# One projection for queries and keys, with the rotary swap done by VectorE's reading

**Profiler page.** The page is one execution under the profiler, slowest core; times in us unless marked ns, Lnnn a source line. Parts: engine busy times, 40 slices in busy tenths (PEclk is TensorE's granted clock), DMA queues, the critical chain, the costliest instruction groups (busy, mean ns, idle before and its releaser), DMA issues.

```text
span 547.5 us, 8901 instructions
## 1 busy us (share of the span) xinstructions
PE 492.9 (90%) x3498; PEld 300.9 (55%) x3498; DVE 395.3 (72%) x751; ACT 267.5 (49%) x498; POOL 204.2 (37%) x151
## 2 busy tenths in 40 slices
PE   4588569838999999999999999999999999999996
PEld 0325346525565656565656565656565757575552
DVE  0378485399898888888888898988888886663510
ACT  2321124313464646565656464646464656564663
POOL 1010100246646464645455554546464644110100
PEclk9997959967999999999999999999999999999999
DMA  8795001010111111111102020202020001000010
GB/s 301 230 414 172 1 1 60 1 61 0 61 20 56 25 48 33 39 42 25 55 15 67 8 73 3 78 1 80 1 80 1 20 1 20 2 20 1 20 20 19
DMA packets 26325, 29.77 MB, mean 54 GB/s; under 512 B 22284, under 2 KB 22540, under 8 KB 25644
## 3 DMA queue, kind: packets, MB, share of 16 engines
q1 hardware_dynamic: 25852, 28.78, 16.9%
q10 hardware_dynamic: 432, 0.43, 0.2%
HBM read 24.41 MB, written 4.79 MB: 53 GB/s over the span
## 4 chain that ended last, share of the span: by engine, by line
PE 40%; DVE 35%; POOL 14%; issue 8%; ACT 1%; DMA 1%; POOLq 0%; DVEq 0%; ACTq 0%
DVE prod L865 9%; PE yb L641 9%; POOL st L265 7%; POOL h L273 7%; PE zb L623 6%; PE zb L624 5%; DVE ztok L845 4%; DVE f_t L884 3%; PE mb L604 3%; DVE km L891 3%; PE mb L481 2%; PE mb L498 2%; PE mb L684 2%; PE zb L684 2%; DVE qr L901 2%
## 5 line engine op out<-in xcount | busy, mean ns | idle before, releaser
L273 POOL TENSOR_TENSOR h<-h,prod 128x512 f32<-128x512 f32 x91 | 125.1, 1375 | 104.1 <-DVE prod L865 96.4
L362 ACT ACTIVATE hid<-zb 128x512 f32<-128x512 f32 (+1 forms) x264 | 136.8, 591 | 44.9 <-PE zb L624 44.9
L641 PE MATMUL yb<-hid,w_t 128*64 128x512 f32 (+1 forms) x528 | 131.2, 603 | 0.0
L623 PE MATMUL zb<-f_t,w_hi 128*128 128x512 f32 (+1 forms) x264 | 114.1, 433 | 0.9 <-ACT hid L362 0.9
L265 POOL TENSOR_TENSOR st<-st,neghalf 128x8 f32<-128x8 f32 (+1 forms) x34 | 53.6, 1579 | 162.7 <-DVE st L839 162.7
L624 PE MATMUL zb<-f_t,w_lo 128*128 128x512 f32 (+1 forms) x264 | 104.0, 394 | 0.0
L865 DVE TENSOR_TENSOR prod<-xt,wd 128x768 f32<-128x768 f32 x96 | 91.1, 993 | 0.0
L623 PEld LDWEIGHTS zb<-f_t,w_hi 128*128 128x128 f32 x264 | 50.0, 189 | 29.8 <-ACT hid L362 16.0
L641 PEld LDWEIGHTS yb<-hid,w_t 128*64 128x64 f32 x528 | 31.7, 137 | 44.1 <-issue 29.9
L624 PEld LDWEIGHTS zb<-f_t,w_lo 128*128 128x128 f32 x264 | 50.4, 191 | 6.1 <-issue 0.2
L498 PE MATMUL mb<-body_t,z_t 64*128 64x128 f32 x516 | 43.3, 310 | 3.0 <-DVE qm L891 1.5
(11 more groups left out here) (123 smaller groups left out, 657.3 us busy)
## 6 DMA issues: line engine op xcount, KB each, us to landing
xt<-xs SPq DMA_DIRECT2D x16, 792.0 KB, 4.3
out<-o_t SPq DMA_DIRECT2D x32, 128.0 KB
ximg<-x SPq DMA_DIRECT2D x2, 1024.0 KB, 7.4
ximg<-x SPq DMA_DIRECT2D x1, 2048.0 KB, 8.7
tabq_t<-tabq SPq DMA_DIRECT2D x1, 1792.0 KB, 13.9
tabk_t<-tabk SPq DMA_DIRECT2D x1, 1792.0 KB, 17.6
wd<-wdd SPq DMA_DIRECT2D x8, 144.0 KB, 3.1
wdd<-wsb SPq DMA_DIRECT2D x4, 144.0 KB
```

What stands on the lines that cost most here:

```text
L273: pool.tensor_tensor(acc, prod[:, 0] if a == 1 else acc, prod[:, a], ALU.add).then_inc(pool_sum, 1)
L362: act.activation(hid[:, s % 8, 0:w], zb[hidden(f, s) % 3][:, 0:w], ACT.Gelu).then_inc(hid_sb, 1)
L623: pe.matmul(z[:, 0:w], w1_hi[:, we], f1_t[f % 2][:, cols], start=True, stop=False)
L641: last = pe.matmul(y[D * b:D * b + D, 0:w], w2_t[:, e * D:e * D + D], hid[:, (nb * e + b) % 8, 0:w], start=False, stop=e == E - 1)
```

**Timings so far.**

| | before |
|---|---|
| median of 3 runs | 547.0 us |
| the profiled execution: its own time / span | 549.41 us / 547.5 us |
| TensorE (PE) busy | 492.9 us, 90% |
| VectorE (DVE) busy | 395.3 us, 72% |
| ScalarE (ACT) busy | 267.5 us, 49% |
| GpSimd (POOL) busy | 204.2 us, 37% |
| chain that ended last, shares by engine | PE 40%, DVE 35%, POOL 14% |

**Computes.**

```python
# per image: x (4097, 64)
z = layernorm(h)
Q = xpos_rope(z @ W_Q); K = xpos_rope(z @ W_K, downscale=True); V = z @ W_V
h = h + (einsum('bnd,bmd->bnm', Q, K) * D) @ V          # D: causal, 0.96875**(n-m)
# rope: r1 = (x1*cos - x2*sin)*scale ; r2 = (x1*sin + x2*cos)*scale, neighbours x1, x2
z = layernorm(h)
mask = two best experts of z @ Wg + bg
y = gelu(z @ W1[e] + b1[e]) @ W2[e] + b2[e]             # for all e
h = h + sum over e of mask[e] * y[e]
```

**Patch.** One product of 128 columns makes queries and keys side by side. VectorE multiplies the result by a cosine table and then, reading PSUM with neighbours exchanged (step -1 over pairs), by a sine table; two folds make keys and queries. For the class token the rotation is a copy. The two products with the experts' second bias become one, by a wider transposed gate row. In the attention output all products with the scores go ahead of the wait for the state. Keys are transposed before queries. The places of the other instructions in the queues stay.

```diff
-            def q_mm(t):
-                pe.wait_ge(z_sb, t + 1)
-                pe.wait_ge(h2_done, t)
-                qk_mm(t, 0).then_inc(q_ps, 1)
-            def k_mm(t):
-                pe.wait_ge(q_mul, t + 1)
-                qk_mm(t, P).then_inc(k_ps, 1)
+            def qk_mm(t):
+                pe.wait_ge(z_sb, t + 1)
+                pe.wait_ge(h2_done, t)
                 for c in range(chunks(t)):
                     cols = slice(c * C, c * C + C)
                     for b in range(batches(t)):
                         half = slice(D * b, D * b + D)
+                        last = pe.matmul(mb[:, b, cols], z_t[half, cols], qk_t[half, :], start=True, stop=True)
+                last.then_inc(qk_ps, 1)
...
+            def spin(t):
+                if t == 0:
+                    return
+                dve.wait_ge(qk_ps, t + 1)
+                lo = place(t) * NT
+                ps = mb[:, 0:2, :]
+                dve.tensor_tensor(cosm[:, :, :, :].rearrange("p b c k -> p b (c k)"), ps,
+                                  cos_t[:, lo:lo + NT].unsqueeze(1).broadcast_to([P, 2, NT]), ALU.mult).then_inc(cos_mul, 1)
+                swapped = bass.AP(ps.tensor, ps.offset + 1, [ps.ap[0], [NT, 2], [2, NT // 2], [-1, 2]])
+                sines = sin_t[:, lo:lo + NT].rearrange("p (k r) -> p k r", r=2)
+                dve.tensor_tensor(sinm[:, :, :, :].rearrange("p b c (k r) -> p b (c k) r", r=2), swapped,
+                                  sines.unsqueeze(1).broadcast_to([P, 2, NT // 2, 2]), ALU.mult).then_inc(sin_mul, 1)
+            def fold(t, dst, lo, done):
+                if t == 0:
+                    dve.wait_ge(qk_ps, 1)
+                    dve.tensor_copy(dst[:, 0], mb[:, 0:1, lo:lo + D].broadcast_to([P, 2, D])).then_inc(done, 1)
+                    return
+                dve.wait_ge(cos_mul, t)
+                dve.wait_ge(sin_mul, t)
+                one, two = (m[:, :, :, lo:lo + D].rearrange("p b c d -> p c b d") for m in (cosm, sinm))
+                dve.tensor_tensor(dst[:, :, :, :], one, two, ALU.add).then_inc(done, 1)
...
# second bias, TensorE
-                    for b in range(nb):
-                        rows = P if nb == 2 else D
-                        pe.matmul(y[0:rows, 0:w], b2_t[:, b * P:b * P + rows], f2_t[f % 2][:, b * NT:b * NT + w],
-                                  start=b == 0, stop=False)
+                    pe.matmul(y[0:D * nb, 0:w], b2_t[:, 0:D * nb], f2_t[f % 2][:, 0:w], start=True, stop=False)
...
# main loop, VectorE
                 if is_turn(t):
-                    q_spin(t)
+                    spin(t)
                 if is_turn(n):
                     dve.wait_ge(gt_ps, n)
                     norm_scale(1, n, z2tok)
                 if is_turn(t):
+                    k_fold(t)
                     q_fold(t)
-                muls(0, 3)
+                muls(f + 4, 0, 3)
                 if is_turn(n):
                     f1_low(n)
-                if is_turn(t):
-                    k_spin(t)
-                    k_fold(t)
-                if is_turn(n):
                     gates(n)
```

More of the change, by code:

```diff
@@ L34, with build @@
 K_CONV1, K_CONV2, K_BN, K_CB2, K_SEL, K_HEAD = 0, 32, 160, 165, 166, 168
-K_QK, K_WV, K_TABC, K_CAUSAL, K_WG, K_BG, K_ORDER, K_BODY = 0, 256, 320, 448, 576, 584, 592, 600
-def build(nc, x, xs, cls, head, bodyk, w1hi, w1lo, w2, b2, tabq, tabk, out):
+K_QK, K_WV, K_CAUSAL, K_WG, K_BG, K_ORDER, K_BODY = 0, 128, 192, 320, 328, 336, 344
+def build(nc, x, xs, cls, head, bodyk, w1hi, w1lo, w2, b2, tabcos, tabsin, out):
     ctx = ExitStack()
@@ L54, in build @@
         body_t = sb("body_t", [P, K_BODY])
-        qk_t, wv_t = body_t[:, K_QK:K_QK + 256], body_t[:, K_WV:K_WV + D]
-        tabc_t, causal_t = body_t[:, K_TABC:K_TABC + 2 * D], body_t[:, K_CAUSAL:K_CAUSAL + C]
+        qk_t, wv_t = body_t[:, K_QK:K_QK + 2 * D], body_t[:, K_WV:K_WV + D]
+        causal_t = body_t[:, K_CAUSAL:K_CAUSAL + C]
         wg_raw, bg_t, order_t = (body_t[:, k:k + E] for k in (K_WG, K_BG, K_ORDER))
@@ L63, in build @@
         w2_t = sb("w2_t", [P, E * D])
-        b2_t = sb("b2_t", [P, 2 * P], F32R)
+        b2_t = sb("b2_t", [P, P], F32R)
         wg_t = sb("wg_t", [P, 2 * E], F32R)
-        tabq_t = sb("tabq_t", [P, HW])
-        tabk_t = sb("tabk_t", [P, HW])
+        cos_t = sb("cos_t", [P, HW])
+        sin_t = sb("sin_t", [P, HW])
         ximg = sb("ximg", [P, HW])
@@ L82, in build @@
         z_t = sb("z_t", [P, NT])
-        qm = sb("qm", [P, 2, CPT, 2 * D])
+        cosm = sb("cosm", [P, 2, CPT, 2 * D])
+        sinm = sb("sinm", [P, 2, CPT, 2 * D])
         qr = sb("qr", [P, CPT, 2, D])
         q_t = sb("q_t", [P, NT])
-        km = sb("km", [P, 2, CPT, 2 * D])
         kr = sb("kr", [P, CPT, 2, D])
@@ L108, in build @@
         w1_tmp = hid[:, 4:6, :].rearrange("p a b -> p (a b)")
-        b2_raw, b2_tmp = hid[:, 6, 0:2 * P], hid[:, 7, 0:2 * P]
+        b2_raw, b2_tmp = hid[:, 6, 0:P], hid[:, 7, 0:P]
         zb = [ctx.enter_context(nc.psum_tensor(f"zb{i}", [P, NT], F32)) for i in range(3)]
@@ L135, in build @@
         zt_ps, z_sb = sem("zt_ps"), sem("z_sb")
-        q_ps, q_mul, q_rot, qt_ps, qt_sb = (sem(f"q{n}") for n in ("_ps", "_mul", "_rot", "t_ps", "t_sb"))
-        k_ps, k_mul, k_rot, kt_ps, kt_sb = (sem(f"k{n}") for n in ("_ps", "_mul", "_rot", "t_ps", "t_sb"))
+        qk_ps, cos_mul, sin_mul = sem("qk_ps"), sem("cos_mul"), sem("sin_mul")
+        q_rot, qt_ps, qt_sb = sem("q_rot"), sem("qt_ps"), sem("qt_sb")
+        k_rot, kt_ps, kt_sb = sem("k_rot"), sem("kt_ps"), sem("kt_sb")
         sc_ps, prob_sb, du_ps, u_done = sem("sc_ps"), sem("prob_sb"), sem("du_ps"), sem("u_done")
@@ L142, in build @@
         gated, f2_ps, f2_hi, f2_sb = sem("gated"), sem("f2_ps"), sem("f2_hi"), sem("f2_sb")
-        hid_ps, hid_sb, y_ps, y_ev, yt_ps, o_done = (
-            sem("hid_ps"), sem("hid_sb"), sem("y_ps"), sem("y_ev"), sem("yt_ps"), sem("o_done"))
+        hid_ps, hid_sb, w2_done, y_ev, yt_ps, o_done = (
+            sem("hid_ps"), sem("hid_sb"), sem("w2_done"), sem("y_ev"), sem("yt_ps"), sem("o_done"))
         def upto(t, per, j, first):
@@ L163, in hidden, with experts @@
             return upto(f, 16, s, 8)
+        def experts(h):
+            return h + 1 if h < 8 else 8 + (h - 8) // 2 + 1
         def is_turn(t, first=0):
@@ L221, in _ @@
             sp.dma_start(ximg[:, :], x[1]).then_inc(ld_x[2], 16)
-            sp.dma_start(tabq_t[:, 0:NT], tabq[:, 0:NT]).then_inc(ld_tabs, 16)
-            sp.dma_start(tabk_t[:, 0:NT], tabk[:, 0:NT]).then_inc(ld_tabs, 16)
+            sp.dma_start(cos_t[:, 0:NT], tabcos[:, 0:NT]).then_inc(ld_tabs, 16)
+            sp.dma_start(sin_t[:, 0:NT], tabsin[:, 0:NT]).then_inc(ld_tabs, 16)
             load_xt(2)
-            sp.dma_start(tabq_t[:, NT:], tabq[:, NT:]).then_inc(ld_tabs, 16)
-            sp.dma_start(tabk_t[:, NT:], tabk[:, NT:]).then_inc(ld_tabs, 16)
+            sp.dma_start(cos_t[:, NT:], tabcos[:, NT:]).then_inc(ld_tabs, 16)
+            sp.dma_start(sin_t[:, NT:], tabsin[:, NT:]).then_inc(ld_tabs, 16)
             load_xt(3)
@@ L281, in adds @@
             def adds(q, lo, hi):
-                if is_turn(q, 2):
+                if is_turn(q, 4):
                     for a in range(lo, hi):
@@ L292, in _ @@
             for f in range(1, LAST + 2):
-                n, m, q = f + 1, f + 3, f + 4
-                if is_turn(n):
-                    rsqrt(1, n)
+                if is_turn(f + 1):
+                    rsqrt(1, f + 1)
                 if f == 1:
                     adds(4, 3, 9)
[L298 to L301, removed]
+                adds(f + 4, 1, 5)
+                if is_turn(f + 3):
+                    rsqrt(0, f + 3)
+                adds(f + 4, 5, 9)
         @block.scalar
@@ L360, in gelu @@
                 w = chunks(f) * C
-                act.wait_ge(hid_ps, upto(f, 16, s + 1, 8))
-                act.activation(hid[:, s % 8, 0:w], zb[hidden(f, s) % 3][:, 0:w], ACT.Gelu).then_inc(hid_sb, 1)
+                h = hidden(f, s)
+                act.wait_ge(hid_ps, h + 1)
+                if h > 7:
+                    act.wait_ge(w2_done, experts(h - 8))
+                act.activation(hid[:, s % 8, 0:w], zb[h % 3][:, 0:w], ACT.Gelu).then_inc(hid_sb, 1)
             def y_out(f):
                 w = chunks(f) * C
-                act.wait_ge(y_ps, f + 1)
+                act.wait_ge(w2_done, E * (f + 1))
                 rows = P if f > 0 else D
@@ L391, in _ @@
             z_out(0)
+            kt_out(0)
             qt_out(0)
-            kt_out(0)
             pz_out(0)
@@ L414, in _ @@
             f2_high(0)
+            kt_out(1)
             qt_out(1)
-            kt_out(1)
             pz_out(1)
@@ L431, in _ @@
             tap_out(3)
+            kt_out(2)
             qt_out(2)
-            kt_out(2)
             for s in range(4, 8):
@@ L459, in _ @@
                 if is_turn(t):
+                    kt_out(t)
                     qt_out(t)
```

(160 more changed lines are left out.)

8 lines of the change are left out of this document (removed).

**Estimate beforehand.** The prediction took a loop through TensorE and VectorE to bound the steady turn: 14 turns times 0.5 us, plus 7 us, less perhaps 2 us at start and end, gave 552 us, slower by 0.9%; range 539 to 561 us.

**Outcome.** New time over old: 1.0125, so slower.

The kernel after takes 554.1 us (median; 552.43 to 555.31) against 547.4 us for the kernel before (four runs of each): ratio 1.0125, 95% interval 1.0092 to 1.0159. It is slower by 1.3%, though it issues 279 instructions fewer (8622 instead of 8901). The profiled execution took 553.72 us, with a span of 551.8 us (before: 549.41 and 547.5 us).

A forecast was written before the change was run, and what follows sets the result against it.

The forecast's parts named there:

- TensorE's saving becomes a wait: Steady turn, before the gate product: TensorE, 1.4 us lighter, arrives at 296.5 instead of 297.97 and stands about 2.5 us.
- the lateness on VectorE: Gates of a steady turn start near 300.15 instead of 299.66: 0.5 us late, times 14 turns, plus 7 us.
- the gain at the start and the end: Shorter start in turns 0 to 2 and lighter bias at the end give back perhaps 2 us.
- The key half ahead of f1_low makes VectorE late: VectorE, steady turn: 1.9 us of work moves ahead, a gap absorbs some 0.65, f1_low ends 1.2 us later.
- The other side: VectorE's loop has unseen slack; TensorE's 1.4 us are saved in 14 turns, about 528 us; faster by over 0.3%: 0.27.

**Why the prediction was right, with one cost missing in it.**

The kernel was forecast at 552 us, slower by 0.9%, and took 554.1 us, slower by 1.25% (0.9 to 1.6%). The step that it rests on held: TensorE's saving becomes a wait. That the sum came out near, and even that its direction was right, is luck. The main cause of the slowdown, a fall of TensorE's clock in the steady turns worth 9.1 us, isn't in it; against that, the lateness on VectorE was 2.5 us and not 7, and the gain at the start and the end 7.3 us and not 2. Without the clock the kernel would by these figures have been some 5 us faster than before.

**TensorE's saving becomes a wait: right.** The claim was that a steady turn is a loop that also runs through VectorE, so that a lighter TensorE only stands longer. With seven of eight products of the second projection taken out of the kernel before, and nothing else changed, the steady turns took 27.73 us against 27.72, although the same cut shortened the last two turns, which are TensorE's, by 0.53 us each. With one projection and VectorE's order put back as it was, the undisturbed turn was 27.95 us, the excess being VectorE's own split instructions, and TensorE stood 1.73 us for ztok (the normalized tokens that VectorE writes for the next attention turn). TensorE was over 95% busy in the steady turns before the change, and was not what set their length. The sign of it was the 0.5 to 0.8 us that TensorE's transpose of these tokens waited for ztok in every turn.

**The key half ahead of f1_low makes VectorE late: right in kind, half the size.** It was put at 0.5 us a turn; it was 0.25. Counted from the start of h2 (the sum that ends a turn's attention), f1_low ended at 11.99 us instead of 11.03, so 0.96 us later and not 1.2; the gates then waited 1.15 us for their product where the 1.9 us of the key half had been, and began 0.2 us later. The wider gate row added 0.04. Over the 11 steady turns this made 2.5 us, where 14 turns of 0.5 us had been counted.

**The missing step: TensorE's clock.** The prediction said that TensorE would stand 2.5 us before the gate product and gave that standing no price of its own. It stood 0.52 us for the GELU (ScalarE's part of the experts), 1.04 for f1_low and 0.78 for ztok, 2.34 us a turn instead of 0.77, and in 7 of 11 steady turns the granted clock then fell to 0.50 (1.2 GHz) for some 3 to 7 us of full work: the eight expert products behind the gate product took up to 3.68 us instead of 1.94, and turns of 28.0 us became 28.8 to 30.4. That is 9.1 of the 11.6 us that these turns lost, and the main cause of the slowdown. With dead products (matmuls whose result nobody uses) in the two new waits, and VectorE untouched, one of 11 turns was long instead of 7, the 11 took 309.0 us instead of 316.9, and the kernel 550.1 us instead of 554.1, although TensorE did more, 4.3 us of it in the last two turns with attention, where it only cost time. The Trainium skill, "TensorE: Matmul & The Clock Gate", section "A second HAM failure mode: psum-queue depth-cycling", tells of a kernel whose short idle times between groups of matmuls made the clock swing; this trace agrees, with no single wait in the steady turns above 1.04 us where it fell.

**The start and the end: undersized.** Perhaps 2 us were to come back; it was 7.3. The start gained 4.7 us. There turns wait for one another, and the second projection behind the first spin is gone; but TensorE's clock differed there too (from 40 to 60 us 0.78 before and 0.99 after, from 100 to 120 us 0.84 and 0.66), so how much of it the shorter chain gave is not shown. The last two turns with attention have no taps for VectorE; TensorE was busy throughout them before, and the lighter queue shows there with 1.1 us each. The rest of the span gave 0.5 us.

**The other side.** It was that VectorE's loop has slack which one turn doesn't show, for 528 us. None shows: what follows the gates began 0.26 us later, and the undisturbed turn was longer by about as much, 27.98 us against 27.73. Moving f1_low ahead of two tap products did remove the wait of the gate product, but two of VectorE's gate steps then took 0.41 and 0.93 us instead of 0.22, the turn stayed at 28.03 us, and TensorE stood 2.13 us for ztok instead; with 9 of 11 turns longer than that the kernel took 566.1 us.

What stays open: which of the short waits matters most to the clock, and why every fourth turn escaped it. Taken over all kernels, long turns grow more frequent with what TensorE stands in an undisturbed turn: none of 11 at 0.77 us (before) and at 0.96 (lighter second projection), one at 0.78 (both new waits filled), four at 1.3 (only the wait of the gate product filled), four at 2.25 (VectorE's order put back), seven at 2.34 (the change), nine at 2.65 (f1_low early). But the one fall left with both waits filled came some 15 us after TensorE's last wait, so a wait just before it isn't always the cause. Only one execution of each kernel was traced, and the number of falls may differ from run to run: the mean granted clock of the four runs of the kernel after lay between 0.913 and 0.934.

**What to carry to other kernels.**

When work leaves an engine that is busy 97% of a turn, look first for the wait that recurs in every turn, however short: here 0.8 us of TensorE standing for VectorE pointed to VectorE's chain, and taking work from TensorE alone, with no effect on the turn, confirmed it. Price the standing that the change creates, not only the work that it removes: on TensorE several short waits in a turn can cost clock in the work behind them, and here that cost 9.1 us where VectorE's lateness cost 2.5. To test such a suspicion, fill the wait with dead work and leave everything else alone.

**What the runs showed of the hardware that was not expected.**

The granted clock fell to half in turns with no wait above 1.04 us, and stayed there through 3 to 7 us of uninterrupted products. VectorE's small steps on 64 elements, 0.22 us each, took 0.41 and 0.93 us where GpSimd's additions of 512 elements ran beside them (f1_low ahead of two taps); in the kernels before and after, these additions ended ahead of the gates or began behind them, and no such step took more than 0.23 us. That the additions are the reason was not tested by itself.
